# Feed-forward: the next group's first layers moved behind the second iteration's, and the control rounds handed over in halves of 512 columns

### What does this kernel compute?

```python
logits = gelu(xf @ router_w1 + router_b1) @ router_w2 + router_b2
topk_p, topk_i = top_k(softmax(logits), 2)      # weights normalised
v, integrated = 0, xf
for _ in range(2):
    ctx = concatenate([integrated, v], -1)
    shared_ctrl = gelu(ctx @ shared_w1 + shared_b1) @ shared_w2 + shared_b2
    x_sh, v_sh = inl(shared_ctrl, integrated, v, mu)
    ctrl = experts(ctx, topk_i)                 # gelu(ctx @ w1[e] + b1[e]) @ w2[e] + b2[e]
    x_r, v_r = sum over the 2 experts of weight * inl(ctrl, integrated, v, mu)
    x_next, v_next = sw * (x_sh, v_sh) + (1 - sw) * (x_r, v_r)
    halt = sigmoid(gelu(integrated @ halt_w1 + halt_b1) @ halt_w2 + halt_b2)
    integrated, v = integrated + halt * (x_next - integrated), v + halt * (v_next - v)
refined = gelu(integrated @ refine_w1 + refine_b1) @ refine_w2 + refine_b2
out = xf + integration_weight * refined

def inl(ctrl, xs, vs, mu):
    a, b, g = split(ctrl, 3)
    v_next = sigmoid(a) * vs - softplus(b) * (xs - mu)
    return xs + 0.1 * sigmoid(g) * v_next, v_next
```

### What does the change do?

The first layers A of the next group are computed right behind the first layers C of the second iteration, before `part_d`; so `part_b` of the next group follows `part_d` directly. Router logits, the transposed one-hot, the four mask products and the masking of the next group move forward with them, and HS, HL, HG, cw1 and cw2 exist twice. The flips of the group before (j0, j1) stand between the two halves of `part_b`, and the refinement's first layer between the flips of the two blocks. A control round is handed over to ScalarE one bank of 512 columns at a time, and ScalarE evacuates it in two activations. The second layer's pieces are spread a little differently. The ring of weight pieces has 10 slots instead of 12. Left out of the diff: the waits of VectorE in `first` and `second`, renumbered from r + n to 2 * r + 2 * n.

```diff
 EPS = 1e-5
...
+    HS = [nxt("HS%d" % i, 256, BF16) for i in range(2)]
     HX = nxt("HX", 1024, BF16)
-    HL = nxt("HL", 1024, BF16)
-    HG = nxt("HG", 1024, BF16)
+    HL = [nxt("HL%d" % i, 1024, BF16) for i in range(2)]
+    HG = [nxt("HG%d" % i, 1024, BF16) for i in range(2)]
...
-    def count_route(g):
-        count_pass(g, "lg", "v_x")
-        count_pass(g, "oh", "v_x")
-        for i in range(4):
-            count_pass(g, "m%d" % i, "a_x")
     count_tiles(0, "R", 2)
-    count_route(0)
+    count_tiles(0, "A", 7)
+    for name, engine in (("lg", "v_x"), ("oh", "v_x"), ("m0", "a_x"), ("m1", "a_x"), ("m2", "a_x"), ("m3", "a_x"),
+                         ("h0", "v_x")):
+        count_pass(0, name, engine)
     for g in range(NG):
-        count_tiles(g, "A", 7)
-        count_pass(g, "h0", "v_x")
         if g >= 1:
             count_tiles(g - 1, "E", 16)
             count_pass(g - 1, "j0", "v_x")
@@ -908,9 +904,14 @@
         if g + 1 < NG:
             count_tiles(g + 1, "R", 2)
         count_tiles(g, "C", 7)
+        if g + 1 < NG:
+            count_tiles(g + 1, "A", 7)
+            count_pass(g + 1, "lg", "v_x")
         count_pass(g, "h1", "v_x")
         if g + 1 < NG:
-            count_route(g + 1)
+            for name, engine in (("oh", "v_x"), ("m0", "a_x"), ("m1", "a_x"), ("m2", "a_x"), ("m3", "a_x"),
+                                 ("h0", "v_x")):
+                count_pass(g + 1, name, engine)
     count_tiles(NG - 1, "E", 16)
     count_pass(NG - 1, "j0", "v_x")
...
         def part_a(g):
-            if g >= 2:
-                t.wait_ge(sem["v_f"], 2 * (g - 2) + 1)
-            first_layers(g, "A", [xfTv[:, kc, :] for kc in range(8)])
-            halt(g, 0)
+            first_layers(g, "A", [xfTv[:, kc, :] for kc in range(8)], 0, 7)
...
-        def control(r, s, b, pg):
-            if r >= 2:
-                t.wait_ge(sem["a_c"], r - 1)
+        def control(r, it, s, b, pg):
             tok = slice(b * 128, (b + 1) * 128)
             for hf in range(2):
-                ps = bank(2 * (r % 2) + hf)
+                n = 2 * r + hf
+                if n >= 4:
+                    t.wait_ge(sem["a_c"], n - 3)
+                ps = bank(n % 4)
                 cols = slice(pg * 1024 + hf * 512, pg * 1024 + hf * 512 + 512)
                 if s == 0:
-                    mm = t.matmul(ps, HS[0:65, tok], SHW[0:65, cols], start=True, stop=True)
+                    mm = t.matmul(ps, HS[it][0:65, tok], SHW[0:65, cols], start=True, stop=True)
                 elif s == 1:
                     for c in range(3):
-                        t.matmul(ps, HLv[:, c, tok], CWv[:, c, cols], start=c == 0, stop=False)
-                    mm = t.matmul(ps, HLv[0:72, 3, tok], CWv[0:72, 4, cols], start=False, stop=True)
+                        t.matmul(ps, HLv[it][:, c, tok], CWv[:, c, cols], start=c == 0, stop=False)
+                    mm = t.matmul(ps, HLv[it][0:72, 3, tok], CWv[0:72, 4, cols], start=False, stop=True)
                 else:
-                    t.matmul(ps, HGv[:, 0, tok], CWv[:, 5, cols], start=True, stop=False)
+                    t.matmul(ps, HGv[it][:, 0, tok], CWv[:, 5, cols], start=True, stop=False)
                     for c in range(1, 4):
-                        mm = t.matmul(ps, HGv[:, c, tok], CWv[:, c, cols], start=False, stop=c == 3)
-            mm.then_inc(sem["t_c"], 1)
+                        mm = t.matmul(ps, HGv[it][:, c, tok], CWv[:, c, cols], start=False, stop=c == 3)
+                mm.then_inc(sem["t_c"], 1)
...
         def part_b(g, b):
-            if b == 0:
-                t.wait_ge(sem["v_hm"], 10 * g + 6)
-                t.wait_ge(sem["a_g"], tile_no[g, "A", 2] + 1)
             for k in range(6):
-                control(rnd(g, 0, b, k), k % 3, b, 1 + k // 3)
-                if g >= 2 and 6 * b + k < 9:
+                if b == 0 and k == 0:
+                    t.wait_ge(sem["a_g"], tile_no[g, "A", 2] + 1)
+                if b == 0 and k == 1:
+                    t.wait_ge(sem["v_hm"], 12 * g + 6)
+                control(rnd(g, 0, b, k), 0, k % 3, b, 1 + k // 3)
+                if g >= 2 and 6 * b + k < 8:
                     pieces_f(g - 2, 1, 2 * (6 * b + k), 2)
         def part_d(g, b):
-            if b == 0:
-                t.wait_ge(sem["v_hm"], 10 * g + 10)
-                t.wait_ge(sem["a_g"], tile_no[g, "C", 2] + 1)
             for k in range(9):
+                if b == 0 and k == 0:
+                    t.wait_ge(sem["a_g"], tile_no[g, "C", 2] + 1)
+                if b == 0 and k == 1:
+                    t.wait_ge(sem["v_hm"], 12 * g + 12)
                 if k < 3:
-                    control(rnd(g, 1, b, k), k, b, 1)
+                    control(rnd(g, 1, b, k), 1, k, b, 1)
                 else:
-                    control(rnd(g, 1, b, k), (k - 3) // 2, b, 2 if k % 2 == 1 else 0)
-                if g >= 1 and b == 0:
-                    pieces_f(g - 1, 0, 2 * k, 2)
-                if g + 1 < NG and b == 1 and 4 <= k < 8:
-                    route_mask(g + 1, k - 4)
+                    control(rnd(g, 1, b, k), 1, (k - 3) // 2, b, 2 if k % 2 == 1 else 0)
+                if g >= 1 and b == 0 and k >= 2:
+                    pieces_f(g - 1, 0, 2 * (k - 2), 2 if k < 8 else 4)
+                if g + 1 < NG and b == 0 and 1 <= k < 5:
+                    route_mask(g + 1, k - 1)
         def part_e(g):
...
             t.wait_ge(sem["a_g"], tile_no[g, "E", 15] + 1)
-            if b == 0 and g + 1 < NG:
+            if b == 0 and g + 2 < NG:
+                t.wait_ge(sem["a_g"], tile_no[g + 2, "A", 6] + 1)
+            if b == 0 and g + 2 == NG:
                 t.wait_ge(sem["a_g"], tile_no[g + 1, "C", 6] + 1)
...
+        part_a(0)
         route_logits(0)
         route_turn(0)
         for i in range(4):
             route_mask(0, i)
+        halt(0, 0)
         for g in range(NG):
-            part_a(g)
+            part_b(g, 0)
             if g >= 1:
                 flip_last(g - 1)
-            part_b(g, 0)
             part_b(g, 1)
+            t.wait_ge(sem["v_cb"], 6 * g + 2)
+            flip(g, "i0", IB[0])
+            flip(g, "v0", VB[0])
             if g >= 1:
                 part_e(g - 1)
-            for b in range(2):
-                t.wait_ge(sem["v_cb"], 6 * g + 2 * b + 2)
-                flip(g, "i%d" % b, IB[b])
-                flip(g, "v%d" % b, VB[b])
+            t.wait_ge(sem["v_cb"], 6 * g + 4)
+            flip(g, "i1", IB[1])
+            flip(g, "v1", VB[1])
             if g + 1 < NG:
                 route_tiles(g + 1)
             for name in ("i1", "v1"):
                 t.wait_ge(sem[left(g, name)[0]], left(g, name)[1])
-            first_layers(g, "C", [intTv[:, kc, :] for kc in range(8)] + [vTv[:, kc, :] for kc in range(8)])
+            rhs = [intTv[:, kc, :] for kc in range(8)] + [vTv[:, kc, :] for kc in range(8)]
+            first_layers(g, "C", rhs, 0, 2)
+            if g + 1 < NG:
+                route_logits(g + 1)
+            first_layers(g, "C", rhs, 2, 7)
             halt(g, 1)
             if g + 1 < NG:
-                route_logits(g + 1)
+                route_turn(g + 1)
+                part_a(g + 1)
             part_d(g, 0)
             if g + 1 < NG:
-                route_turn(g + 1)
+                halt(g + 1, 0)
             part_d(g, 1)
         pieces_f(NG - 2, 1, 0, 16)
...
-            gelu(tile_no[g, kind, 2], 64, HS[0:64, :], sb1_pp[0:64, :])
+            gelu(tile_no[g, kind, 2], 64, HS["AC".index(kind)][0:64, :], sb1_pp[0:64, :])
+            if kind == "A" and g > 0:
+                a.wait_ge(sem["v_hm"], 12 * g)
+            if kind == "C":
+                a.wait_ge(sem["v_hm"], 12 * g + 6)
...
         def evac(r, slot, func):
-            a.wait_ge(sem["t_c"], r + 1)
-            a.activation(out=TS[slot], in_=bank(2 * (r % 2), 2), func=func).then_inc(sem["a_c"], 1)
+            for hf in range(2):
+                n = 2 * r + hf
+                a.wait_ge(sem["t_c"], n + 1)
+                a.activation(out=TS[slot][:, hf * 512:(hf + 1) * 512], in_=bank(n % 4), func=func) \
+                    .then_inc(sem["a_c"], 1)
...
                     halt(g, 1)
-                if g + 1 < NG and b == 1 and 4 <= k < 8:
-                    route_mask(g + 1, k - 4)
-            if g + 1 < NG and b == 0:
-                route_weight(g + 1)
+                if g + 1 < NG and b == 0 and 1 <= k < 5:
+                    route_mask(g + 1, k - 1)
+                if g + 1 < NG and b == 0 and k == 3:
+                    route_weight(g + 1)
+                if g + 1 < NG and b == 1 and k == 5:
+                    residual_in(g + 1, 0)
         def finish(B):
...
         route_gelu(0)
+        gelus(0, "A")
         route_weight(0)
         for i in range(4):
             route_mask(0, i)
+        residual_in(0, 0)
         for g in range(NG):
-            gelus(g, "A")
-            residual_in(g, 0)
+            part_b(g, 0)
```

(126 more changed lines are left out.)

### What does the profiler show before the change?

One profiled execution on the slowest core, in us unless ns is written; L12 is line 12 of the kernel. 1 busy time (PEld: TensorE's weight loads), 2 busy tenths in 40 slices (PEclk: granted clock), 3 DMA queues, 4 the chain that ended last, 5 costly groups with the idle time before them and its releaser, 6 DMA issues. The chain is left out here.

```text
span 2614.9 us, 36563 instructions; the slowest of 8 cores (2607.8 to 2614.9 us)
## 1 busy us (share of the span) xinstructions
PE 2216.5 (85%) x11344; PEld 1036.1 (40%) x11344; DVE 1040.6 (40%) x1427; ACT 1649.4 (63%) x1938; POOL 255.2 (10%) x316
## 2 busy tenths in 40 slices
PE   5999990999999999999998946797888888888875
PEld 3434440333333333333333423353544445454533
DVE  5433651000000000000010735867575758576761
ACT  1343321999999999999999344655454545454541
POOL 1200003200000000000000310001010111111112
PEclk9999995999999999999999978898988888888897
DMA  9943418923322222111110750043444435252546
GB/s 177 160 108 98 130 65 137 105 56 65 70 55 58 53 54 33 30 29 29 30 29 13 230 181 1 25 130 114 138 131 127 131 119 155 96 169 82 169 135 195
DMA packets 239896, 255.69 MB, mean 98 GB/s; under 512 B 145425, under 2 KB 159761, under 8 KB 237666
## 3 DMA queue, kind: packets, MB, share of 16 engines
q1 hardware_dynamic: 191522, 216.15, 30.7%
q0 software_dynamic: 48192, 37.21, 9.0%
HBM read 227.14 MB, written 50.59 MB: 106 GB/s over the span
## 5 line engine op out<-in xcount | busy, mean ns | idle before, releaser
L705 ACT ACTIVATE Ab<-pf 128x1024 bf16<-128x1024 f32 x1024 | 943.5, 1207 | 61.3 <-PE pf L678 60.3
L678 PE MATMUL pf<-Ab,Vb 128*65 128x512 bf16 x2048 | 611.4, 379 | 70.9 <-ACT Ab L705 36.9
L664 PE MATMUL pf<-QTa,KTa 65*128 65x512 bf16 x2048 | 610.3, 379 | 28.5 <-DMA QTa<-C 27.6
L1179 ACT ACTIVATE T<-pf 128x1024 f32<-128x1024 f32 x240 | 242.7, 1023 | 198.1 <-PE pf L1027 99.8
L678 PEld LDWEIGHTS pf<-Ab,Vb 128*65 128x65 bf16 x2048 | 223.3, 110 | 312.2 <-issue 94.2
L722 DVE COPY Osb<-pf 65x1024 f32<-65x1024 f32 x32 | 39.1, 1221 | 677.3 <-PE pf L678 677.3
L664 PEld LDWEIGHTS pf<-QTa,KTa 65*128 65x128 bf16 x2048 | 146.8, 96 | 353.2 <-issue 314.1
L393 PE MATMUL pf<-XnT,wT 128*128 128x512 bf16 x768 | 182.1, 383 | 2.0 <-DVE wT L443 1.1
L1026 PE MATMUL pf<-CW,HL 128*128 128x512 bf16 x480 | 159.1, 448 | 19.0 <-ACT T L1179 19.0
L525 ACT ACTIVATE sqt<-Kst 128x512 bf16<-128x512 bf16 x64 | 40.4, 631 | 171.8 <-DVE Kst L468 171.5
L1090 PE MATMUL pf<-ring,hrT 128*128 128x512 bf16 x512 | 143.5, 409 | 2.0 <-DMA ring<-s_fw 1.5
(11 more groups left out here) (223 smaller groups left out, 2571.2 us busy)
## 6 DMA issues: line engine op xcount, KB each, us to landing
ring<-s_fw SPq DMA_DIRECT2D x384, 256.0 KB, 3.8
xt<-xb SPq DMA_DIRECT2D x32, 512.0 KB, 10.5
s_v<-Vst SPq DMA_DIRECT2D x8, 1040.0 KB, 6.4
Vb<-s_v SPq DMA_DIRECT2D x16, 520.0 KB, 9.9
s_kt<-Kst SPq DMA_DIRECT2D x8, 1024.0 KB, 4.2
KTa<-s_kt SPq DMA_DIRECT2D x16, 512.0 KB, 6.2
rb<-s_rc SPq DMA_DIRECT2D x32, 256.0 KB, 3.8
f2f<-fw SPq DMA_DIRECT2D x16, 512.0 KB, 7.2
```

The lines of the kernel that those rows point to most:

```text
L664: mm = t.matmul(bank(2 * (m % 3) + hf), KTa[bi][0:65, kt * 128:(kt + 1) * 128], QTa[bi][0:65, q0:q0 + 512], start=True, stop=True)
L678: mm = t.matmul(bank(6 + hf)[0:65, :], Vbv[:, kt, :], Abuf[m % 3][:, hf * 512:(hf + 1) * 512], start=kt == 0, stop=kt == 31)
L705: a.activation(out=Abuf[m % 3], in_=bank(2 * (m % 3), 2), func=AF.Exp, scale=0.125) \
L1179: a.activation(out=TS[slot], in_=bank(2 * (r % 2), 2), func=func).then_inc(sem["a_c"], 1)
```

### How fast was the old version?

| | |
|---|---|
| median of 3 runs | 2615.08 us (2614.4 to 2616.49) |
| the profiled execution | 2616.43 us, its slowest core's span 2614.9 us |
| spans of the 8 cores | 2607.8 to 2614.9 us |
| busy, of the span | TensorE 85%, ScalarE 63%, VectorE 40%, GpSimd 10% |
| mean granted TensorE clock | 0.930 on the slowest core |

### What was expected?

The prediction took a ring of handovers between VectorE's chain and TensorE to bound each feed-forward turn. Its terms, 104 + 28 - 42 - 10 = 80 us gained, gave 2535 us, 8 in 10 between 2475 and 2595.

### Did it help?

Run time went down by 3.0%.

The changed kernel took 2537.88 us against 2615.78 us before: a ratio of 0.970, 95% interval 0.9678 to 0.9722. The profiled execution took 2534.93 us, with a span of 2533.4 us on its slowest core. The first two times are medians of four runs, of which one on either side was slower (10 and 3%, in the changed kernel with four of the cores at a lower clock); of the other three they are 2537.3 and 2615.1 us, and such medians, with ratios to the kernel before on the same chip, are given from here on.

What follows compares the result with a forecast made beforehand.

Steps and rivals of the forecast that it cites:

- a ring of handovers between VectorE and TensorE: In the feed-forward's seven group turns: VectorE's long chain (`second`, then `first`) and TensorE bound a turn; no engine is full.
- TensorE's three waits for VectorE: In the feed-forward: waits for halt copy (48.5 us), OHT (40.0) and masked HG (15.4), together 104 us, get covering work.
- the clock gives back 28 us: After TensorE's waits, 512-column products run at the 1.2 GHz level; removing the waits gains 4 us a turn, 28 in all.
- the first layers A before `second` cost 42 us: Between masking and `second`: 56 matmuls, about 6 us a turn, during which VectorE idles, 42 us in seven turns.
- the evacuations in halves cost some 10 us: On ScalarE: 0.59 us twice against 1.02, 38 us over 240 rounds, mostly hidden; 10 us counted in the sum.
- The way to the other side: ScalarE waits before the second residual; `first` stalls some 8 us a turn, giving about 2640 us; chance of slower 0.09.

### Why the total was right and the reasons for it only in part

**The main cause.** VectorE has the same work in a turn from one group to the next before and after (595 and 597 us in seven turns), and it waits 85 us less in it for rounds, logits and hidden values to arrive (249 to 164 us); that is the gain of 80 us. Such a sum can be made for any engine. That VectorE's chain is the one that sets the turn was tried. A VectorE operation repeated 32 times in the changed kernel raised VectorE's busy time by 50.5 us and the kernel's time by 50.3. In the old kernel the same edit raised them by 51.2 and 30.1, so there VectorE had slack for two fifths. Requesting the weights earlier took away the 39 us that TensorE waited for them and changed nothing (ratio to the kernel before 0.9715 against 0.970); TensorE then waited for its banks instead, and all its waits together fell by 6 us. What a faster TensorE would give was not run: its work stands wherever VectorE waits. The longer ones of VectorE's waits, added up from the trace for seven turns:

| us in seven turns | before | routing, flips and E moved, in the old kernel | changed, but A and masking behind `second` | changed |
|---|---|---|---|---|
| for the second iteration's hidden values (HX) and the router's logits | 98.7 | 69.1 | 64.2 | 64.8 |
| start of `second`, until four rounds are evacuated | 59.8 | 77.0 | 53.2 | 80.1 |
| later in `second` | 20.8 | 5.4 | 3.2 | 3.3 |
| inside `first` | 61.0 | 64.6 | 46.5 | 6.9 |
| sum of these waits | 240 | 216 | 167 | 155 |
| seven turns | 871.0 | 848.3 | 800.5 | 791.2 |
| the kernel | 2615.1 | 2590.7 | 2540.8 | 2537.3 |

**No single move carries it.** Three parts alone in the old kernel (2615 to 2620 us on its chip each time) gave 0.7 to 0.8% each: the handover in halves 2601.6 us, the routing ahead 2596.7, the order of flips and E 2594.2. Routing with flips and E gave 2590.7, little more than one of them. The table shows where the routing loses: VectorE's `route` fills the wait for HX now (30 us less), and the wait at the start of `second`, which it used to fill, is 17 us longer. Why flips and E add so little to it stays open. The first layers A ahead of `part_d`, the move that names the change, are worth nothing that can be measured on top of the rest: with them put back the kernel took 2540.8 us, ratio 0.9708. They take 40 us out of `first` and put 27 in front of `second`. (The seven turns are 9 us shorter with A ahead, but begin 5.6 us later, because one group's A falls before them; the difference of the whole times is 3 us, within the intervals.)

**What stays open.** From 2590.7 to 2540.8 us four or five moves act together: halves, the first round free of the masking, pieces from the third round, the earlier residual, the loads. The trace shows the waits at the start of `second` falling by 24 us and those in `first` by 18, and at one place how (the second slot came 4.7 us after the masking instead of 8.8). How these 50 us divide was not run. Two of the moves were undone or altered alone in the changed kernel and moved next to nothing there, the halves (2546.9 us with whole rounds, ratio 0.972) and the loads (2544.6 us, 0.9715), which points to the others, the free first round, the later pieces and the earlier residual, without showing it.

**The prediction, point by point.**

- That no engine is full and a ring of handovers between VectorE and TensorE sets the turn: right. But it then counted the gain on TensorE's side only.
- The step that failed most: that TensorE's three waits for VectorE (for the halt copy, the transposed one-hot and the masked HG), 104 us, vanish: they did, and yet they were not the gain. Waits of 39 us for the weight ring and 19 us more for evacuations came in their place; all waits of TensorE fell by 43 us only (152.5 to 109.2). The forecast had credited the 104 us in full and put nothing against them for the ring.
- That the clock gives back 28 us, since shorter waits leave fewer matmuls at the 1.2 GHz level: right in kind and size. The granted clock in the seven turns rose from 0.89 to 0.94, and over the whole kernel the same 11344 matmuls were busy 31 us less (2216.5 to 2185.5 us). This is a share of the same 80 us, seen from TensorE.
- That the first layers A before `second` cost 42 us: over-sized. VectorE's wait there grew by 20 us (59.8 to 80.1), in which the routing's move and the later pieces have a part too; with A alone put back it was 53.2, so A costs 27.
- That the evacuations in halves cost some 10 us: they cost nothing that shows. ScalarE's busy time did rise, by 17 us where the forecast had 38, since two halves back to back take 1.09 us and not twice 0.59; but in the old kernel the halves alone saved 18 us, and in the changed kernel the time with whole rounds was the same within the intervals (0.972 against 0.970). That slots and banks are handed on sooner is the likely reason, not shown. The Trainium skill ("ScalarE: Activation LUTs", What ACT_TABLE_LOAD costs) gives an activation with immediate operands 186 ns plus 0.833 ns an element and an overlap of about 93 ns between neighbours; by it a split would cost an estimated 93 ns, and the trace shows 70 (1.09 against 1.02).
- The way to the other side, ScalarE standing before the second block's residual until `first` stalls and the kernel takes 2640 us: ScalarE did stand there, up to 10.4 us at a time and 69 us in all (13 times), but VectorE waited only 6.9 us in `first`. A wait of one engine is no delay as long as the engine with the chain is fed.

So the sum came out right with terms that did not, and that it came out at 80 us is in part luck. The forecast had 104 - 42 - 10 = 52 us of net waits and 28 of clock. Seen from TensorE the 80 us are 43 of shorter waits and 40 of matmul time less 3 of longer gaps; of the 40 about 30 are the clock and about 10 are matmuls that no longer lie within the seven turns, most of them one group's A. Seen from VectorE, whose chain sets the time, they are 85 of shorter waits less a few microseconds of drains and work. Of the terms of the sum only the clock kept its size as a gain; above all, the first layers A are not the lever.

The Trainium skill ("Perfetto Trace Analysis", Identifying the Most-Contended Engine) says to optimize the engine with the highest occupancy first, but not to judge TensorE by its matmul busy share, rather by its FLOP utilization and by the share of its weight loads. In the seven turns before the change the matmuls were busy 83% of the time, the weight loads 47% (405.3 of 871.0 us) and VectorE 68%. By the matmuls TensorE would be the one to work on, by the weight loads VectorE; the trace agrees with the second reading, since VectorE's chain set the time.

### What carries over to other kernels?

When engines hand work round in a ring, follow the one whose work between two turns stays the same and list its waits, place by place, before and after: a wait taken away at one place is gained only as far as it does not come back at the next (here 40 us saved in `first` came back as 27 in front of `second`). The traces suggest, without a run of each alone, to issue first whatever does not depend on the slow input (here the round that needs no mask) and to leave filler work (here weight pieces) until the chain is fed. A busy engine's own waits prove little; adding work to the other engine tells in one run how much of its time is paid, and so does removing one wait, if the trace then shows that it did not return elsewhere. Before the lengths of a stretch are compared in two kernels, see that both hold the same work: count the instructions.

### What did the runs show of the hardware?

An addition of VectorE on two operands of 128x1024 took 3.33 us instead of 1.23 where a GpSimd addition of the same size ran beside it (the longest and the median of 16 on one line; 3.26 us on the same line before). The timeline of the changed kernel:

```profile
2004.46 2.35 POOL L1511 TENSOR_TENSOR FO<-FO,XB 128x1024 f32<-128x1024 f32 x1 [7.36 <-ACT FO L1241]
...
2004.56 3.33 DVE L1436 TENSOR_TENSOR T<-T,T 128x1024 f32<-128x1024 f32 x1
```

The operation started 0.1 us behind GpSimd's and ended 1.1 us behind its end. In the feed-forward seven operations of VectorE took over 3 us, in the kernel before and in the changed one, and each of them began while a GpSimd addition ran; with 39 us of VectorE operations added, six more did so, among them casts that took 2.66 us instead of 0.69. That the one caused the other was not tried by taking GpSimd's addition away. The Trainium skill ("GPSIMD Engine Reference", its table of specifications) says that GpSimd's interfaces to SBUF are shared with VectorE, with contention for VectorE instructions with two SBUF inputs; the 2.1 us here agree. They lie on VectorE's chain, about once a turn, before and after the change alike.
